# The first key and query weights in two halves each, and the first tile's products in that order

**Profile.** How to read it: one execution, slowest core, us unless ns; L and a number is a source line. 1 busy time by engine, 2 the same in 40 slices (tenths; PEclk the granted TensorE clock), 3 DMA queues, 4 the chain that set the end, 5 groups by cost and what they waited for, 6 DMA issues and landing times.

```text
span 85.1 us, 1573 instructions; the slowest of 8 cores (84.0 to 85.1 us)
## 1 busy us (share of the span) xinstructions
PE 79.6 (94%) x578; PEld 71.5 (84%) x578; DVE 65.9 (78%) x97; ACT 38.3 (45%) x93; POOL 58.8 (69%) x64
## 2 busy tenths in 40 slices
PE   5986899999999999999999999999999999999940
PEld 4764799999999997999999996995878888888830
DVE  2063526586559886995999899999997999999980
ACT  6332489744968080799153463342320223322200
POOL 0000099999999999719999999998960689983000
PEclk9999999999999999999999999999999999999999
DMA  2869999999889885599993200000006991000084
GB/s 32 244 154 292 309 323 279 236 242 261 253 270 368 230 238 163 132 166 227 265 293 96 74 0 0 0 0 8 4 0 82 190 201 20 0 0 0 0 324 170
DMA packets 7447, 13.07 MB, mean 154 GB/s; under 512 B 912, under 2 KB 1296, under 8 KB 7440
## 3 DMA queue, kind: packets, MB, share of 16 engines
q1 hardware_dynamic: 6912, 11.93, 49.6%
q0 software_dynamic: 528, 1.05, 7.5%
HBM read 11.93 MB, written 1.05 MB: 153 GB/s over the span
## 4 chain that ended last, share of the span: by engine, by line
PE 65%; DVE 18%; DMA 8%; issue 3%; SPq 1%; ACT 1%; DVEq 0%
PE ps_k L342 27%; PE ps_q L342 27%; DMA x_raw<-in_xT 8%; DVE value_terms_apart L651 6%; DVE wk_lo L663 6%; PE ps_o L403 4%; DVE raw L698 2%; DVE value L658 2%; PE ps_o L438 2%; PE ps_o L442 2%; PE ps_o L439 2%; DVE x_raw L651 1%; PE ps_s L416 1%; SPq L299 1%; PE ps_s L414 1%
## 5 line engine op out<-in xcount | busy, mean ns | idle before, releaser
L776 POOL TENSOR_TENSOR wk_lo<-raw,wk_hi 128x512 fp32r<-128x512 f32 x7 | 9.1, 1297 | 10.0 <-ACT wk_hi L507 10.0
L651 DVE SCALAR_TENSOR_TENSOR value_terms_apart<-keys,key_to_value,ps_s 128x768 f32<-128x768 f32 x12 | 11.9, 1002 | 0.5 <-PE ps_s L416 0.5
L808 POOL TENSOR_TENSOR pair_value<-value_terms_apart 128x256 f32<-128x256 f32 x11 | 9.0, 821 | 3.5 <-DVE value_terms_apart L651 3.5
L342 PE MATMUL ps_q<-x_hi,wq_hi 128*128 128x256 f32 x64 | 10.8, 287 | 0.6 <-ACT wq_hi L507 0.6
L531 ACT ACTIVATE keys<-ps_k,neg_cond_key 128x257 f32<-128x257 f32 (+1 forms) x16 | 7.6, 476 | 7.9 <-PE ps_k L342 7.9
L632 DVE SCALAR_TENSOR_TENSOR score_terms_apart<-ps_q,biases,keys 128x768 f32<-128x768 f32 x8 | 8.1, 1013 | 3.7 <-PE ps_q L342 2.5
L342 PE MATMUL ps_k<-x_hi,wk_hi 128*128 128x258 f32 (+1 forms) x64 | 10.7, 286 | 0.3 <-ACT x_hi L514 0.3
L342 PE MATMUL ps_k<-x_hi,wk_lo 128*128 128x258 f32 (+1 forms) x64 | 10.6, 285 | 0.2 <-DVE wk_lo L603 0.2
L342 PE MATMUL ps_k<-x_lo,wk_hi 128*128 128x258 f32 (+1 forms) x64 | 10.7, 285 | 0.0
L342 PE MATMUL ps_q<-x_hi,wq_lo 128*128 128x256 f32 x64 | 10.5, 284 | 0.0
L342 PE MATMUL ps_q<-x_lo,wq_hi 128*128 128x256 f32 x64 | 10.4, 281 | 0.0
(11 more groups left out here) (104 smaller groups left out, 167.9 us busy)
## 6 DMA issues: line engine op xcount, KB each, us to landing
raw<-in_wk SPq DMA_DIRECT2D x8, 256.0 KB, 5.6
raw<-in_wq SPq DMA_DIRECT2D x8, 256.0 KB, 6.4
raw<-in_wv SPq DMA_DIRECT2D x8, 256.0 KB, 5.3
raw<-in_wo SPq DMA_DIRECT2D x8, 256.0 KB, 4.3
x_raw<-in_xT SPq DMA_DIRECT2D x4, 264.0 KB, 6.8
raw<-in_x SPq DMA_DIRECT2D x4, 256.0 KB, 3.9
raw<-in_bo POOLq DMA_DIRECT2D x1, 1024.0 KB, 9.3
out<-raw SPq DMA_DIRECT2D x3, 256.0 KB, 2.4
```

Of the source, the lines that this page charges most:

```text
L342: mm = pe.matmul(dst, stat[a](k), mov[b](k), start=(a, b, k) == (0, 0, 0), stop=(a, b, k) == last)
L651: dve.scalar_tensor_tensor(value_term[n % V_SLOTS], window(c, h), key_to_value[:, c:c + 1], alpha, ALU.add, ALU.mult).then_inc(value_term_ ...
L776: pool.tensor_tensor(w_lo[w][:, c, :], raw_slot(item), w_hi[w][:, c, :].bitcast(F32), ALU.subtract).then_inc(w_low_pool, 1)
L808: pool.tensor_tensor(pair_value[:, n % PAIRS, :], own[:, 0, :], own[:, 1, :], ALU.add).then_inc(pair_ready, 1)
```

**Starting point.**

| | us |
|---|---|
| time, median of 3 runs | 86.77 (86.68 to 86.93) |
| the profiled execution's own time | 86.84 |
| its span, slowest core | 85.1 (cores: 84.0 to 85.1) |
| TensorE busy in matmuls | 79.6 (94%) |
| VectorE busy | 65.9 (78%) |
| GpSimd busy | 58.8 (69%) |
| ScalarE busy | 38.3 (45%) |

**Task.**

```python
def _L0_cond_ref(x, ax, WQ_w, WQ_b, WK_w, WK_b, WV_w, WV_b, WO_w, WO_b):
    nh, d = 16, 64                       # x: 4 x 1024 x 512, ax: 4 x 512
    q = (x @ WQ_w + WQ_b).reshape(Bx, Lx, nh, d)
    k = (x @ WK_w + WK_b).reshape(Bx, Lx, nh, d)
    ak = (ax @ WK_w + WK_b).reshape(Bx, 1, nh, d)
    av = (ax @ WV_w + WV_b).reshape(Bx, 1, nh, d)
    pad_k = jnp.pad(k, ((0, 0), (1, 1), (0, 0), (0, 0)))
    k_shift = jnp.stack([pad_k[:, t:Lx + t] for t in range(3)], axis=3)
    K = concatenate([ak for every token, k_shift], axis=3)
    V = concatenate([av for every token, k_shift], axis=3)
    scores = jnp.einsum('blhd,blhjd->blhj', q, K) / sqrt(d)
    alphas = softmax(scores, axis=-1)
    att = jnp.einsum('blhj,blhjd->blhd', alphas, V).reshape(Bx, Lx, nh * d)
    return x + att @ WO_w + WO_b
```

**Patch.** The first key weight and the first query weight each come in two transfers of 128 x 256 numbers, one for contraction blocks 0 and 1, one for blocks 2 and 3. The queue is now k first half, x blocks 0 and 1, q first half, x blocks 2 and 3, k second half, q second half, k tile 1. ScalarE and VectorE make the high and low parts half by half, each with semaphores of its own. For contraction blocks 2 and 3 TensorE runs all keys' passes, the one with the low part of x last, and then all queries' passes, where before the two took turns.

```diff
--- before.py
+++ after.py
@@ -77,6 +77,9 @@
 SPLIT = [i for i in ITEMS if i[0] in "kqo"]
 
 
+HALF_COLS = (slice(0, KC // 2 * P), slice(KC // 2 * P, KC * P))
+
+
 DVE_LOW = [("k", 0), ("q", 0)]
 POOL_LOW = [i for i in SPLIT if i not in DVE_LOW]
 
@@ -195,6 +198,10 @@
         spread_ready = sem("spread_ready")
         stored = sem("stored")
         warm_set = sem("warm_set")
+
+        first_half_in = {w: sem(f"first_half_in_{w}") for w in "kq"}
+        first_hi_ready = {w: sem(f"first_hi_ready_{w}") for w in "kq"}
+        first_low_ready = {w: sem(f"first_low_ready_{w}") for w in "kq"}
         w_hi_ready = sem("w_hi_ready")
         w_low_dve = sem("w_low_dve")
         w_low_pool = sem("w_low_pool")
@@ -302,10 +309,18 @@
                 k = slice(n * KC // 2, (n + 1) * KC // 2)
                 sp.dma_start(x_raw[:, h, k, :], xT[h, n]).then_inc(x_in[h][n], 16)
 
-            load(("k", 0))
+            def load_first(w, n):
+
+                cols = HALF_COLS[n]
+                arrived = (first_half_in[w], raw_in[ORDER[w, 0] % RING])[n]
+                sp.dma_start(raw_slot((w, 0))[:, cols], wts[w][0][:, cols]).then_inc(arrived, 16)
+
+            load_first("k", 0)
             load_x(0, 0)
-            load(("q", 0))
+            load_first("q", 0)
             load_x(0, 1)
+            load_first("k", 1)
+            load_first("q", 1)
             load(("k", 1))
 
             sp.wait_ge(x_in[0][0], 16)
@@ -359,9 +374,12 @@
             def keys_of(h, c, ks=range(KC), **order):
                 n = SEQ[h, c]
                 before = []
-                if h == 0 and ks[0] == 0:
+                if n == 0 and ks[0] == 0:
+                    pe.wait_ge(first_hi_ready["k"], 1)
+                    before.append(((1, 0, 0), first_low_ready["k"], 1))
+                elif h == 0:
                     pe.wait_ge(w_hi_ready, SPLIT.index(("k", c)) + 1)
-                    before.append(((1, 0, 0), *low_done(("k", c))))
+                    before.append(((1, 0, ks[0]), *low_done(("k", c))))
                 if n == 0:
                     before += X_WAITS
                 if (h, c) == (1, 0):
@@ -377,9 +395,12 @@
             def queries_of(h, c, ks=range(KC), **order):
                 n = SEQ[h, c]
                 before = []
-                if h == 0 and ks[0] == 0:
+                if n == 0 and ks[0] == 0:
+                    pe.wait_ge(first_hi_ready["q"], 1)
+                    before.append(((1, 0, 0), first_low_ready["q"], 1))
+                elif h == 0:
                     pe.wait_ge(w_hi_ready, SPLIT.index(("q", c)) + 1)
-                    before.append(((1, 0, 0), *low_done(("q", c))))
+                    before.append(((1, 0, ks[0]), *low_done(("q", c))))
                 if n >= 2:
                     pe.wait_ge(score_term_ready, n - 1)
                 cols = slice(1, HALF + 1) if h == 0 else slice(0, HALF)
@@ -452,10 +473,8 @@
             warm_up(WARM_BETWEEN)
             queries_of(0, 0, first)
 
-            last = (0, 1, KC - 1)
-            for passes in (PASSES[0::2], PASSES[1:2]):
-                keys_of(0, 0, second, passes=passes, last=last)
-                queries_of(0, 0, second, passes=passes, last=last)
+            keys_of(0, 0, second, passes=PASSES[0::2] + PASSES[1:2], last=(0, 1, KC - 1))
+            queries_of(0, 0, second)
             for c in range(1, NC):
                 keys_of(0, c)
                 queries_of(0, c)
@@ -506,6 +525,15 @@
                 act.wait_ge(*raw_arrived(item))
                 act.activation(w_hi[w][:, c, :], raw_slot(item), ACT.Copy).then_inc(w_hi_ready, 1)
 
+            def first_high(w, n):
+
+                if n == 0:
+                    act.wait_ge(first_half_in[w], 16)
+                else:
+                    act.wait_ge(*raw_arrived((w, 0)))
+                act.activation(w_hi[w][:, 0, HALF_COLS[n]], raw_slot((w, 0))[:, HALF_COLS[n]],
+                               ACT.Copy).then_inc((first_hi_ready[w], w_hi_ready)[n], 1)
+
             def x_high(h, n):
                 k = x_piece(h, n)
                 for part in range(2):
@@ -549,12 +577,14 @@
 
             act.wait_ge(warm_set, 2)
             act.activation(warm_exp, warm_exp, ACT.Exp)
-            weight_high(("k", 0))
-            ahead = iter(SPLIT[1:])
+            first_high("k", 0)
+            ahead = iter(SPLIT[2:])
             x_high(0, 0)
             x_high(0, 1)
-            weight_high(next(ahead))
+            first_high("q", 0)
             x_high(0, 2)
+            first_high("k", 1)
+            first_high("q", 1)
             for _ in range(2):
                 weight_high(next(ahead))
             for c in range(NC):
@@ -597,11 +627,15 @@
                 ins.then_inc(dve_step, 1)
                 return steps[0]
 
-            def weight_low(item):
-                w, c = item
-                dve.wait_ge(w_hi_ready, SPLIT.index(item) + 1)
-                dve.tensor_tensor(w_lo[w][:, c, :], raw_slot(item), w_hi[w][:, c, :].bitcast(F32),
-                                  ALU.subtract).then_inc(w_low_dve, 1)
+            def first_low(w, n):
+
+                if n == 0:
+                    dve.wait_ge(first_hi_ready[w], 1)
+                else:
+                    dve.wait_ge(w_hi_ready, SPLIT.index((w, 0)) + 1)
+                cols = HALF_COLS[n]
+                dve.tensor_tensor(w_lo[w][:, 0, cols], raw_slot((w, 0))[:, cols], w_hi[w][:, 0, cols].bitcast(F32),
+                                  ALU.subtract).then_inc((first_low_ready[w], w_low_dve)[n], 1)
 
             def x_low(n):
                 k = x_piece(0, n)
@@ -706,15 +740,16 @@
             dve.memset(warm_exp, 0.0).then_inc(warm_set, 1)
             dve.memset(first_score_term[:, TAPS, :], 0.0).then_inc(warm_set, 1)
 
-            lows = iter(DVE_LOW)
             x_low(0)
             x_low(1)
-            for _ in DVE_LOW:
-                weight_low(next(lows))
+            first_low("k", 0)
+            first_low("q", 0)
             dve.wait_ge(x_in[0][1], 16)
             dve.tensor_copy(x_hi[:, 0, KC - 1, :], x_raw[:, 0, KC - 1, 0:XCOLS]).then_inc(last_x_hi_ready, 1)
+            first_low("k", 1)
             x_low(2)
             x_low(3)
+            first_low("q", 1)
             dve.wait_ge(small_in, 16)
             dve.tensor_scalar(neg_bk[:], bk, -1.0, None, ALU.mult).then_inc(neg_bk_ready, 1)
             for c in range(NC):
```

**Forecast.** Start bounded by x's landing, with GpSimd's low part for the second tile's keys close behind. Sum: 0.0 from the first tile, 0.0 from that low part, 0.1 to 0.2 us for smaller transfers: 86.9 us, range 86.4 to 87.4.

**After the run.** The kernel now needs 0.91% more time.

The changed kernel takes 87.72 us where the kernel before takes 86.81 (medians of 14 runs each): a ratio of 1.0091, with a 95% interval of 1.0069 to 1.0113. The ratio leaves out runs that some cores lengthened at a lower granted clock, so it is not the quotient of the two medians. By it the changed kernel is slower by 0.8 us. The profiled execution took 87.83 us; its span is 86.0 us on the slowest core (84.8 to 86.0 over the cores), against 85.1 (84.0 to 85.1) before.

The account below looks back on a forecast made before the run.

Parts of the forecast that it names:

- no change: Whole kernel: no change in time, chance 0.37, against 0.28 for faster and 0.35 for slower.
- what bounds the start: Start: waits through x's landing at 8.71 us; GpSimd's subtraction for the second tile's keys, ending 11.75, eats any earlier gain.
- the row up to the low parts of x: Behind x: key half rounded to 8.95 us, subtracted to 9.35, both x pieces subtracted to 10.1.
- 0.8 us gained at x, 0.8 us spent behind it: First tile: x lands at about 7.9 us instead of 8.71; the 0.8 us goes on the halves' later arrival.
- a first tile done 0.02 us later than before: End of the first tile, after six query products in one block: near 10.95 us instead of 10.93.
- the last subtraction put at nothing: VectorE's row before the first tile's end: counted to both x pieces at 10.1 us, no time for the query half's subtraction.
- the price of smaller transfers: Ahead of the second tile's key weight: 256 more and smaller packets, two more issues, estimated at 0.1 to 0.2 us.

**Why the prediction was wrong.**

The prediction was 86.9 us, in a range of 86.4 to 87.4, with no change as the likeliest case. The kernel before took 86.81 us in the final comparison and the changed one 87.72 (ratio 1.0091, 1.0069 to 1.0113).

**The main cause.** The second halves of the first two weights are rounded and subtracted only after x blocks 2 and 3 have landed. Behind the landing of x VectorE has a row of four subtractions, the first of which must wait for the key half, where it had two. From the rounding of x to the start of the second tile it is 3.2 us on the mean of the cores, where it was 2.1, and x comes only 0.18 us sooner to pay for it. The first tile ends later on every core, and TensorE carries the loss to the end: the second tile starts at 11.26 us on the mean instead of 10.33. Of these 0.93 us some 0.13 had been waiting time for GpSimd before, and 0.8 remain. With whole transfers in the old queue order and only these late conversions and their order of products, the kernel was 2.0% slower than before (1.0150 to 1.0254; 1.4% by the median of its four shortest executions); the order of products by itself made no difference (1.0002). With the changed transfers kept and only the two x subtractions moved ahead of the key half's, with TensorE's passes in the matching order, the 0.9% fell to 0.3% (1.0000 to 1.0058).

**Right for the kernel before: what bounds the start.** The prediction said that a start gained ahead of the first tile is waited away behind it, because GpSimd's subtraction for the second tile's keys ends at 11.75 us. In the kernel before, the product with that low part did begin right behind GpSimd on six of eight cores. In the changed kernel there was no gain to wait away: on the slowest core that product started at 13.12 us, held by TensorE's own order, when GpSimd had ended at 11.49.

**Right: the row up to the low parts of x.** The prediction put x at 7.9 us, the key half at 8.5, and the end of the two x subtractions at 10.1. The means of the eight cores in the changed kernel are 8.02, 8.51 and 10.06.

**Wrong: 0.8 us gained at x, 0.8 us spent behind it.** This is the step that failed. The 0.8 gained was read from one core, the slowest, on which x was rounded at 8.74 us and the second tile began at 10.76. Over the eight cores these were 8.20 and 10.33. So the prediction set a typical core of the changed kernel against an unusually late one of the kernel before. On the mean 0.18 us was gained (0.6 on that core) and 1.1 spent. The second tile starts 0.93 us later on the mean: 0.43 of that is the difference between 10.76 and 10.33. Another 0.3 is the row behind x, which was longer than its sum even where nothing disturbed it: a first tile done 0.02 us later than before would have the second start at 10.78, and on the six cores with neither a slowed subtraction nor the slower TensorE clock it started at 11.03. The last 0.2 is the two other cores (12.16 and 11.77). Three profiles with whole transfers have x rounded at 8.20, 8.08 and 8.08 us on the mean, four with the changed ones at 8.02, 8.05, 7.87 and 7.89, so the gain is nowhere near 0.8. The sum took it that 256 KB fewer ahead of x would come off in full, at the pace between two landings. The transfers' own totals show that bytes ahead are a poor measure: up to 8.71 us the core before had moved 1.61 MB, where the transfers up to and including x hold 1.06 MB, and up to 8.13 us the changed core had moved 1.29 MB, where they hold 0.80. So x lands while much of what stands behind it has already moved. By the Trainium skill's page "DMA: Bandwidth & Descriptors", section "Why a DMA increments its semaphore by 16 and not by 1", a transfer runs on up to 16 engines that finish independently, and only the full count means that all its data has landed. These totals agree with it; no run here shows the single shares.

**Wrong: the last subtraction put at nothing.** The prediction's row ended with the two x subtractions, at 10.1 us. The query half's subtraction, which the changed kernel puts behind them, is not in its sum. At its usual 0.42 us it would have run to about 10.5, and GpSimd's subtraction in the kernel before starts at 10.46: a few tenths later, and it lies inside. On the slowest core it started at 10.27, 0.08 us behind GpSimd's, and took 1.50 us instead of 0.42. The Trainium skill's page "SBUF — State Buffer", section "Who interferes with whom", has the rule: a VectorE instruction with two SBUF inputs contends with a GpSimd instruction that reads SBUF, and the order of issue decides which of them blocks. The trace agrees in both directions. This collision should have been a rival in the prediction. As an estimate from the rows of the kernel before alone, a subtraction that begins inside GpSimd's 10.46 to 11.75 ends at about 12.1, which is 1.2 us late on such a core and puts the kernel at about 88.0 us.

How much of the 0.9% is the collision? With GpSimd held back until VectorE was done, no such subtraction took over 0.43 us and the kernel was still 0.67% slower (1.0031 to 1.0102). So the longer row is the greater part. What the collision adds is not measured, as this interval and that of the 0.91% overlap. It strikes one core of eight in the profile, but the time is that of the slowest core.

**Smaller: the price of smaller transfers.** The prediction gave 0.1 to 0.2 us to them as a later landing of the second tile's weight, an estimate for which it had no row. The weight was rounded at 9.54 us on the mean instead of 9.28, 0.26 later, and it did not bind. What it left out is their effect on x blocks 0 and 1, which were rounded at 4.83 us on the mean instead of 4.38, and at 5.4 to 5.7 us on four cores. By itself this does not bind either: cores 3 and 7, with 5.54 and 5.40, start the second tile at 11.02 and 10.67, cores 1 and 2, with 4.24 and 3.94, at 10.77 and 10.94. But with the halves directly behind each other and every conversion early, the kernel was 2.9% slower (1.0252 to 1.0333), by single cores on which that x was rounded at 6.5 us and later and TensorE then ran at its slower level for about four microseconds. In the changed kernel one core of eight shows this in a mild form. Timeline of core 0:

```profile
5.71 0.73 ACT L542 ACTIVATE x_hi<-x_raw 128x258 fp32r<-128x258 f32 x2 [2.09 <-DMA x_raw<-in_xT]
...
9.19 0.63 PE L357 MATMUL ps_q<-x_lo,wq_hi 128*128 128x256 f32 x2
...
9.62 0.63 PE L357 MATMUL ps_q<-x_hi,wq_lo 128*128 128x256 f32 x2
...
11.06 0.40 PE L357 MATMUL ps_q<-x_hi,wq_hi 128*128 128x256 f32 x2
...
11.30 0.39 PE L357 MATMUL ps_q<-x_lo,wq_hi 128*128 128x256 f32 x2
```

A pair takes 0.43 us at 9.19 and 0.24 at 11.06, and this core's span grew by 1.0 us (84.6 to 85.6) with no slowed subtraction. How much of the 0.9% this adds over many runs stays open; the 0.3% left with the x subtractions moved ahead (1.0000 to 1.0058) is a rough upper bound for it.

**What to carry to other kernels.**

When a transfer is moved behind the one that bounds the start, count the work that its data needs: it moves too, and stands in a row behind the landing instead of under it. Read a landing on all cores before calling it a gain: each core's transfers land at other times, and the slowest core of a profile is a late one, and a gain read from it alone is too large. If new work on VectorE comes to lie where GpSimd works on SBUF, look which starts first, and price the second by the whole instruction of the other.

**What the runs showed of the hardware.**

**VectorE and GpSimd.** The second to start waits for the first. VectorE's 128x256 subtraction took 0.42 us alone and 1.50 behind GpSimd's; even an instruction with one input tensor, of 128x8 numbers, took 1.25 us (11.69 on the slowest core) where it took 0.17 before. At a near tie either can win: on core 1 of the changed kernel that small instruction is recorded 0.03 us behind GpSimd's (10.03 and 10.00) and took 0.17. Where VectorE was first, GpSimd paid. Core 4 of the changed kernel (timeline):

```profile
10.39 0.42 DVE L637 TENSOR_TENSOR wq_lo<-raw,wq_hi 128x256 fp32r<-128x256 f32 x1
10.49 1.47 POOL L811 TENSOR_TENSOR wk_lo<-raw,wk_hi 128x512 fp32r<-128x512 f32 x1 [10.04 <-ACT wk_hi L526]
10.72 1.26 DVE L754 TENSOR_SCALAR neg_bk<-biases 128x8 f32<-128x8 f32 x1
```

VectorE's took its usual 0.42, GpSimd's 1.47 instead of 1.30, and the small one behind them 1.26.

**TensorE's pace and the granted clock.** In the kernel whose first two weights come in two transfers each at their old place, three cores took 0.43 us for a pair of products until some time between 11.3 and 13.1 us, the pace of the 1.2 GHz level. The profile's windows of core 0 (us, busy times, PEclk, DMA share, GB/s) have the granted clock at 1.00 in that very stretch:

```profile
9.00:11.00 2.00, 2.00 (x9) 1.81 (x9) 2.00 (x5) 1.02 (x2) 1.30 (x1) 1.00 0.94 205
11.00:13.00 2.00, 2.00 (x11) 2.00 (x11) 0.19 (x1) 0.23 (x1) 1.43 (x2) 1.00 0.89 261
```

On core 1 of the same run the granted clock was 0.54 from 8 to 10 us and 0.60 from 10 to 12, at the same 0.43 us a pair up to 11.30. So PEclk shows the slower level on one core and not on another, and the distance between products is the surer sign: 0.215 or 0.12 us for 258 columns here. What TensorE did before: it had been idle at the start for 1.44 us on core 0, 1.78 on core 1 and 2.23 on core 3, the three with the slower stretch, while core 5 had no gap before its first product at 5.50 and was at 0.24 us a pair from 7.01. The length of the gap does not decide alone: core 6 of this run, after 0.86 us of idling, was at 0.24 us a pair from 8.37, and core 0 of the changed kernel, after 0.57 us, was at 0.43 until 10.47. That the gap is the reason was not tried.

**Single cores at a lower clock.** A core with a mean granted clock between 0.96 and 0.985 is in 1 of 46 executions of the kernel before, in 4 of 14 of the changed one, in 3 of 6 with the late conversions alone and in 5 of 6 with the splitting alone. This points to the changes making such cores more frequent. One was profiled in the changed kernel with the old order on TensorE and VectorE: behind a wait of 0.97 us for a slowed subtraction the granted clock was 0.50 from 12 to 14 us. That such waits bring the lower clock about was not tried.
